# In three full attentions, GpSimd splits the negated maxima into parts and VectorE takes the reciprocals one maximum later

**Trace summary.** How to read it: one execution, slowest core, us unless ns; L and a number is a source line. 1 busy time by engine, 2 the same in 40 slices (tenths; PEclk the granted TensorE clock), 3 DMA queues, 4 the chain that set the end, 5 groups by cost and what they waited for, 6 DMA issues and landing times. The chain is left out here.

```text
span 9331.6 us, 113480 instructions
## 1 busy us (share of the span) xinstructions
PE 7811.5 (84%) x40468; PEld 3444.7 (37%) x40468; DVE 5853.5 (63%) x9610; ACT 4528.7 (49%) x5720; POOL 433.0 (5%) x629
## 2 busy tenths in 40 slices
PE   6666888898688889769886867888888799997999
PEld 4442222444322234346542433322234333442344
DVE  6756888343588844439854544589966666553455
ACT  7874777433377743443334323357762455433232
POOL 0000000000000000001100000000000111100000
PEclk8777999999799999879998988989999799998999
DMA  0001000000100000002100000110000100000000
GB/s 11 1 1 46 15 18 8 19 0 2 43 18 15 11 19 1 1 29 68 51 9 2 9 2 10 26 28 18 16 9 3 49 21 15 15 0 1 0 15 9
DMA packets 168946, 148.28 MB, mean 16 GB/s; under 512 B 97392, under 2 KB 132528, under 8 KB 167152
## 3 DMA queue, kind: packets, MB, share of 16 engines
q1 hardware_dynamic: 168432, 141.48, 5.3%
HBM read 112.30 MB, written 27.53 MB: 15 GB/s over the span
## 5 line engine op out<-in xcount | busy, mean ns | idle before, releaser
L1235 DVE TENSOR_REDUCE a_halves<-a_ring 128x1 f32<-128x512 f32 (+3 forms) x3840 | 2311.8, 656 | 393.4 <-PE a_ring L1074 278.6
L1219 ACT ACTIVATE a_prob<-a_s_ps 128x1024 f32<-128x1024 f32 (+3 forms) x1920 | 1810.5, 980 | 825.6 <-PE a_s_ps L1111 820.4
L510 ACT ACTIVATE m_gated<-m_gate_ps,m_ba 128x512 f32<-128x512 f32 x896 | 615.2, 687 | 1329.5 <-PE m_gate_ps L427 1243.0
L1074 PE MATMUL a_ring<-a_ks,a_qs 51*128 51x512 bf16 (+3 forms) x3840 | 1070.1, 385 | 186.2 <-DVE a_halves L1235 160.4
L457 PE MATMUL m_out_ps<-m_hid,m_wd 128*128 128x512 f32 x2048 | 1051.4, 595 | 3.5 <-DVE m_hid L659 3.5
L1127 PE MATMUL a_o_ps<-a_prob,v 128*9 128x512 f32 (+3 forms) x7680 | 979.5, 592 | 2.9 <-ACT a_prob L1219 1.4
L1111 PE MATMUL a_s_ps<-a_qs,a_ks 51*128 51x512 bf16 (+3 forms) x3840 | 741.9, 379 | 117.9 <-ACT a_qs L1197 56.4
L659 DVE TENSOR_TENSOR m_hid<-m_gated,m_weight_ps 128x512 f32<-128x512 f32 x512 | 351.9, 688 | 559.2 <-PE m_out_ps L457 360.5
L650 DVE SCALAR_TENSOR_TENSOR m_hid<-m_up_ps,m_bb,m_gated 128x512 f32<-128x512 f32 x384 | 288.2, 751 | 466.7 <-PE m_out_ps L457 461.2
L457 PEld LDWEIGHTS m_out_ps<-m_hid,m_wd 128*128 128x128 f32 x2048 | 385.9, 191 | 479.0 <-issue 449.4
L1111 PEld LDWEIGHTS a_s_ps<-a_qs,a_ks 51*128 51x128 bf16 x3840 | 184.9, 93 | 996.1 <-ACT a_prob L1219 621.6
(11 more groups left out here) (483 smaller groups left out, 10414.2 us busy)
## 6 DMA issues: line engine op xcount, KB each, us to landing
s_cn<-c_rows SPq DMA_DIRECT2D x64, 512.0 KB, 3.6
heads<-i_part SPq DMA_DIRECT2D x192, 128.0 KB, 1.7
a_qs<-heads SPq DMA_DIRECT2D x768, 32.0 KB
a_ks<-heads SPq DMA_DIRECT2D x768, 32.0 KB
m_wa<-in_L_ffn_W SPq DMA_DIRECT2D x2, 2048.0 KB
m_wd<-in_L_ffn_W SPq DMA_DIRECT2D x2, 2048.0 KB
x<-in_L_attn_a_x SPq DMA_DIRECT2D x1, 2048.0 KB, 7.4
a_qs<-a_zero_bf SPq DMA_DIRECT2D x128, 12.0 KB
```

Source lines behind the costliest of these rows:

```text
L510: nc.scalar.activation(gated[0:rows, u % 2, :], gate_ps[0:rows, u % 2, :], ACT.Silu if glu else ACT.Relu, bias=bias).then_inc(s.gated, 1)
L1074: mm = nc.tensor.matmul(ring[:, (use + i) % 3, 0:keys], qs[rows, g, pair, q * 128:(q + 1) * 128], ks[rows, g, pair, kh * TB:kh * TB + keys ...
L1219: nc.scalar.activation(prob[:, step % 4, 2 * pair:2 * pair + 2, off:TB], s_ps[:, use % 2, :, off:TB], ACT.Exp, scale=SCALE).then_inc(s.s_r ...
L1235: V.reduce_max(halves[:, q // 4, j * 4 + q % 4, kh:kh + 1], ring[:, use % 3, 0:keys], AX.X).then_inc(s.ring_read, 1)
```

**Old kernel.**

| what | value |
|---|---|
| time, median of 3 runs (lowest, highest) | 9347.06 us (9336.45, 9350.65) |
| the profiled execution: its own time, its span | 9333.3 us, 9331.6 us |
| busy over the span: PE, DVE, ACT, POOL | 84%, 63%, 49%, 5% |
| 900 to 1500 us (24 half steps): DVE reductions of the ring | 770, 484.3 us busy, mean 683 ns |
| the same: DVE idle before them | 61.2 us, 58.2 of it for PE's a_ring (L1074) |
| the same: POOL's copy of the reciprocals (L1033) | 24, mean 613 ns |
| the same: `nmax` and the four operations of the split, mean each | 187, 182, 175, 183, 186 ns |
| 850 to 1700 us: PE busy, DVE busy, ACT busy, POOL busy | 749.19, 713.33, 600.25, 25.12 us |
| the same: granted TensorE clock | 0.97 |

**Reference program.**

```python
scores = jnp.einsum('bqhd,bkhd->bhqk', q, k) / np.sqrt(DK)
attn = jax.nn.softmax(scores, axis=-1)
o = jnp.einsum('bhqk,bkhd->bqhd', attn, v).reshape(B, S, D)
x = x + o @ w_o + b_o
```

**Change tried.** In the full attentions the four operations that split the negated maxima run on GpSimd, each waiting on the one before by the same semaphore. VectorE goes on after `nmax`. The reciprocals of the sums run on VectorE behind the maximum that follows the sums in the ring instead of ahead of it. In every attention `nmax` of a later half step also waits for the last operation of the split before; the causal attention is otherwise unchanged.

```diff
@@ gpsimd
+            def split_maxima(it):
+
+                pool.wait_ge(s.chain, it * 5 + 1)
+                if it >= 2:
+                    pool.wait_ge(s.rows, it - 1)
+                parts = nparts[:, it % 2]
+                nc.gpsimd.tensor_copy(parts[:, :, 0], nmax[:]).then_inc(s.chain, 1)
+                pool.wait_ge(s.chain, it * 5 + 2)
+                nc.gpsimd.tensor_tensor(nrest[:], nmax[:], parts[:, :, 0], ALU.subtract).then_inc(s.chain, 1)
+                pool.wait_ge(s.chain, it * 5 + 3)
+                nc.gpsimd.tensor_copy(parts[:, :, 1], nrest[:]).then_inc(s.chain, 1)
+                pool.wait_ge(s.chain, it * 5 + 4)
+                nc.gpsimd.tensor_tensor(parts[:, :, 2], nrest[:], parts[:, :, 1], ALU.subtract).then_inc(s.chain, 1)
+
+            if not causal:
+                split_maxima(0)
             for it in range(STEPS):
                 for kt in range(steps(it % 2)):
                     if it and 2 * kt > tail(it % 2)[0] and 2 * kt - 2 <= tail(it % 2)[0]:
                         invert_rows(it - 1)
                     if causal and kt // 4 == it % 2:
                         mask(it, kt)
+                if not causal and it + 1 < STEPS:
+                    split_maxima(it + 1)
@@ vector, split_maxima
                 parts = nparts[:, half]
+                if it:
+                    dve.wait_ge(s.chain, it * 5)
                 V.tensor_reduce(nmax[:], hs, AX.X, ALU.max, negate=True).then_inc(s.chain, 1)
+                if not causal:
+                    return
                 dve.wait_ge(s.chain, it * 5 + 1)
                 V.tensor_copy(parts[:, :, 0], nmax[:]).then_inc(s.chain, 1)
@@ vector, the loop
+            late = None
             for it in range(STEPS):
                 half = it % 2
                 for n in range(len(units(half))):
                     for m in range(issued(it, n), issued(it, n + 1)):
                         maximum(m, m + tails(it, n))
+                        if late is not None:
+                            invert(it - 1, late)
+                            late = None
+                    if late is not None:
+                        invert(it - 1, late)
+                        late = None
                     if it and n in tail(half):
                         use = issued(it, n + 1) + tails(it, n)
-                        if kinds[use] == "sums":
+                        if kinds[use] == "sums" and not causal:
+                            late = use
+                        elif kinds[use] == "sums":
                             invert(it - 1, use)
                         elif kinds[use] == "spread":
                             weigh(it - 1, use)
```

**Forecast.** Neither TensorE nor VectorE is always busy; they hand three ring banks back and forth, so VectorE's time counts only where TensorE waits or the next bank is written. Saving 96 x 0.24 = 23 us, it predicted 9323 us, range 9285 to 9346.

**After the run.** The kernel needs nearly the same time, 0.25% less.

The changed kernel takes 9320.97 us (median of 18 runs) against 9348.37 us for the kernel before, timed beside it (18 runs). The ratio is 0.9975, with a 95% interval from 0.9968 to 0.9982, so the change saves about 23 us (17 to 30); the two medians lie 27.4 us apart, inside that range. The profiled execution took 9319.6 us, with a span of 9317.8 us.

What follows compares the result with a forecast made beforehand.

Steps and rivals of the forecast that it cites:

- only 0.24 of the 0.76 us would be gained: Nmax's end to weighing, full attentions: the split frees 0.76 us, but the weighing waits for the spread, so 0.24 us gained.
- 0.03 us between the two: Spread's end to weighing: the spread ends at 1205.70 us, the weighing can start only about 1205.73 us.
- the gain would pass on, 96 times: TensorE's next ring matmul waited for the weighing, so 0.24 us passes on in each half step: 96 x 0.24 = 23 us.
- the late reciprocal is neutral: VectorE's reciprocal lies in a gap while the next bank is written; moving it behind the maximum should change nothing.
- the reciprocal's whole 0.24 us: Placed behind the maximum, the reciprocal takes its 0.24 us out of the 0.45 us of idle time that follows.
- GpSimd's copy of the reciprocals begin 0.6 us later: The copy on GpSimd starts 0.6 us later, with over 2 us in hand before the spread.
- GpSimd has time: GpSimd has 7.2 us before the turn's loads for the four split operations; all estimated under 3 us.
- The feared stall of TensorE by the later reciprocal: Later-freed bank stalls TensorE 0.33 us each half step, split gains nothing: 9379 us; chance of slower by over 0.2% 0.06.

**Why the prediction was right.**

**Main cause.** In each half step (four heads, 512 queries) of the three full attentions VectorE takes the negated maximum (`nmax`). Before the change it then ran the four short operations that split it into parts, and after them the weighing, which multiplies the outputs by the reciprocals that TensorE has put into a bank of the ring (the spread). The kernel became faster by 0.25% because, with the four operations on GpSimd, the weighing begins 0.23 us earlier in each half step, and the ring of three banks, which VectorE and TensorE hand back and forth, passes that on to the whole half step: 24.95 us became 24.72 us. With the split moved and the reciprocal left where it was, the kernel took 9316.75 us against 9336.25 us, ratio 0.9976 (0.9967 to 0.9985), the same as the whole change with 0.9975.

**That only 0.24 of the 0.76 us would be gained.** The forecast said that four operations leave VectorE, but that the weighing then waits for TensorE's spread. It does: it begins 0.04 us after the spread ends, and 0.53 us of idle time stand ahead of it. The forecast put 0.03 us between the two, without a measurement for it. Measured gain: 0.23 us. With only the last of the four operations moved, the half step was already down to 24.73 us. With all four moved and the spread cut from four products to two, it fell to 24.27 us and the kernel to 9284.59 us (9343.14 us for the kernel before beside it), while the same cut in the kernel before left the half step at 24.96 us. So the spread is the cap.

**That the gain would pass on, 96 times.** The forecast multiplied: 96 x 0.24 = 23 us. The timed difference is 23 us (17 to 30), and the three attentions together are 25.8 us shorter between their first and last nmax. The mechanism is right, but that the numbers meet so closely is in part luck. Of those 25.8 us the 29 steady half steps of each attention bring 3 x 29 x 0.23 = 20 us; the rest comes from the two at its start, which the sum treated like the others. There a half step without a weighing gains the whole 0.78 us (23.75 to 22.97 us). The very first gained 0.84 us in two attentions (25.92 to 25.08 us) and 1.87 us in one (26.95 to 25.08 us). But this first half step also varies apart from the split: it took 25.91 us with the split on VectorE and only the spread halved, and 26.57 us in the third attention with the split alone moved. The cause is open. Against all this stand 11 us that the stretch between the second and the third full attention took longer in the profiled execution of the changed kernel, with its cause open too.

**That the late reciprocal is neutral.** The reciprocal of the sums, moved behind the next maximum without anything else, gave a ratio of 0.9998 (0.9989 to 1.0007) and 24.96 us a half step. The reciprocal had stood in a gap in which the next bank was still being written; behind the maximum it leaves 0.26 us of that gap empty and shortens a later one from 0.45 to 0.33 us. Two sizes were off. The forecast took the reciprocal's whole 0.24 us out of that later gap, which would leave 0.21 us; only 0.12 us went, as two maxima with the reciprocal between them take 1.40 us (1219.95 to 1221.35 us) where two alone took 1.29 us. And the forecast had GpSimd's copy of the reciprocals begin 0.6 us later. It began 4.22 us ahead of nmax before (1200.80 and 1205.02 us) and begins 3.26 us ahead of it now (1220.94 and 1224.20 us), 0.96 us later: the maximum that now comes first can't begin until its bank is written, 0.33 us after the place where the reciprocal used to begin, and only then takes its 0.6 us. The copy ends at 1221.55 us and the spread begins at 1223.72 us, so 2.17 us were still in hand and the miss cost nothing.

**That GpSimd has time.** Under 3 us were estimated; the split takes from nmax's end at 1224.39 to 1225.55 us, 1.16 us. In the half step before it ended at 1200.83 us, and TensorE's weight loads that read the parts began at 1206.66 us, so that 5.8 us were in hand.

**The feared stall of TensorE by the later reciprocal**, 0.33 us a half step and 9379 us in all, didn't come: the bank of the sums is free again at about 1220.8 us and TensorE has its next ring matmul at 1221.27 us.

**What to carry to other kernels.**

When operations leave an engine, take the gain not from their sum but from the first operation behind them: what else does it wait for, and when does that end? Here one of four moved operations brought nearly all of it, 0.22 of 0.23 us a half step. The steady part and the first steps can have different caps, and the same trace shows both. And a short operation can be free where it stands, in a gap in which the next bank is not yet written; before moving it, look at what its successor waits for.

**What was not expected of the hardware.**

- The small split operations are not much slower on GpSimd than on VectorE. From start to start of two that depend on each other they take 0.28 to 0.29 us on GpSimd against 0.20 to 0.22 us on VectorE. The profile's durations, which are rough on GpSimd, are 212, 218, 211 and 226 ns (mean over 900 to 1500 us) against 182, 175, 183 and 186 ns.
- The weighing takes 687 ns in the kernel after, where GpSimd's operations run beside it, and 680 ns in the kernel before. The 7 ns don't come from GpSimd. With only the last split operation on GpSimd, that operation lies wholly inside the weighing, which follows VectorE's work without idle time and takes 680 ns; in the causal attention of the kernel before, VectorE is idle ahead of each weighing, and it takes 686 to 689 ns, also in the 20 of 28 cases that have no GpSimd operation beside them:

```profile
L1283 DVE TENSOR_TENSOR a_on<-a_o_sb,a_ring x25: 679/680/682, 900.6 to 1494.1; 128x512 f32<-128x512 f32 x25
```

```profile
L1267 DVE TENSOR_TENSOR a_on<-a_o_sb,a_ring x28: 686/686/689, 7356.9 to 7937.6; 128x512 f32<-128x512 f32 x28
```

So the start out of idle time goes with the 7 ns, as it does for the maxima of the kernel before, which take 691 ns behind a gap and 680 ns without one (900 to 1500 us, no GpSimd operation beside them). The Trainium skill, in "SBUF — State Buffer", section "SBUF: two separate sides", has VectorE and GpSimd share one pair of ports as an exclusive lock, which on VectorE's side concerns operations in a two-port mode or with two SBUF inputs; the loser blocks for the whole operation. The weighing has one input in SBUF and one in PSUM. By that rule it isn't blocked, and the trace agrees: with a GpSimd operation of 225 ns beside it, it takes 680 ns, as without.
